# A selective-scan stage: the side work of a pair placed anew over its 16 slots, softplus in four parts, B products on another bank

### What is the reference?

```python
for i in range(2):                        # _block, with rmsnorm(x) as its input
    xz = x @ in_w.T; xb, z = split(xz)
    xb = silu(causal_conv(xb, 4 taps) + cb)
    dt, Bm, Cm = split(xb @ xp_w.T, [8, 16, 16])
    delta = softplus(dt @ dtw.T + dtb)
    dA = exp(delta[..., None] * -exp(a_log))
    mi = delta[..., None] * Bm[:, :, None, :] * xb[..., None]
    # over time: v = 0.6 v + mi;  h = dA h + v;  y = sum over states of h * C
    y = (y + dp * xb) * silu(z)
    x = x + y @ ow.T
```

### What does the change do?

- TensorE: the first three convolution taps move to slot 15 of the pair before and all others to slots 0 and 1; the dt and C product goes from slot 5 to 3, the dt products from 6 to 5, the gate products from 9 and 12 to 8 and 10, the mean square from 13 to 12. The B products go from slot 5 to 7, and into `bank_y` in place of `front[1]`. The state sums are divided anew over slots 9 to 15.
- ScalarE: inner sigmoids from slots 1 and 3 to 0 and 1, the copies from 5 to 3 (dt, C) and 8 (B), softplus from 6 and 8 to 5 and 6, gate sigmoids from 10 and 13 to 9 and 11; squares, rstd and decays are moved too.
- VectorE: softplus is issued in four parts (`log1p_factors`, `log1p`, `make_delta`, `make_u`) over slots 6 to 9; the second half has buffers of its own, in `sz` and `u`. Gated outputs and inner silus go from slots 2 and 3 to 1 and 2, the residual from 6 to 5, gate silus from 11 and 14 to 10 and 12. A sum of states is issued ahead of the carry, not behind it.
- GpSimd: one of the decay copies is issued ahead of the product with C.

With `PE_FROM = (0, 0)` the same eight tiles are summed by VectorE as before. What each instruction computes, its shape and the number of instructions stay as they were.

```diff
+PE_FROM = (0, 0)
+VECTOR_TILES = [k for k in range(UN) if k // ET >= HC or k // ET < PE_FROM[k % ET]]
...
-            mask, log = sg[0], sg[1]
+            def log1p_buffers(i, et):
+                if et == 0:
+                    return line[:, :], quad[:, :], sg[0][:, :], sg[1][:, :]
+                return sz[i % 2][:, 0, :], sz[i % 2][:, 1, :], u[i % 2][:, 0, :], u[i % 2][:, 1, :]
...
                     def b_products(i):
                         pe.wait_ge(s_xb, i * ET + ET)
+                        if i >= 2:
+                            pe.wait_ge(s_res, i - 1)
...
-                                mm = pe.matmul(front[1][0:CH, k * NS:(k + 1) * NS], xb[i % 2][:, et, k * CH:(k + 1) * CH],
+                                mm = pe.matmul(bank_y[0:CH, k * NS:(k + 1) * NS], xb[i % 2][:, et, k * CH:(k + 1) * CH],
...
                     def dt_product(i, et):
-                        pe.wait_ge(s_xpc, i * 3 + 2 + et)
+                        pe.wait_ge(s_xpc, i * 3 + 2)
...
                     def gate_product(i, et):
-                        pe.wait_ge(s_delta, i * ET + et + 1)
+                        pe.wait_ge(s_sd, (i * ET + et) * 2 + 1)
... TensorE, the order of issue
-                    summed = {9: (0, 4), 10: (4, 8), 11: (8, 14), 12: (14, 16), 13: (16, 21), 14: (21, 25), 15: (25, 32)}
+                    inner_taps(1, 0, 0, 3)
+                    summed = {9: (0, 7), 10: (7, 9), 11: (9, 15), 12: (15, 18), 13: (18, 25), 14: (25, 29), 15: (29, 32)}
...
                             if more and k == 0:
-                                inner_taps(n, 0, 0, 2)
+                                inner_taps(n, 0, 3, 4)
+                                inner_taps(n, 1, 0, 1)
                             if more and k == 1:
-                                inner_taps(n, 0, 2, 4)
-                                inner_taps(n, 1, 0, 1)
-                            if more and k == 2:
-                                inner_taps(n, 1, 1, 3)
+                                inner_taps(n, 1, 1, 4)
                             if more and k == 3:
-                                inner_taps(n, 1, 3, 4)
+                                dt_c_product(n)
                             if i and k == 4:
                                 out_product(i - 1)
                             if more and k == 5:
-                                dt_c_product(n)
-                                b_products(n)
-                            if more and k == 6:
                                 dt_product(n, 0)
                                 dt_product(n, 1)
-                            if more and k == 9:
+                            if more and k == 7:
+                                b_products(n)
+                            if more and k == 8:
                                 gate_product(n, 0)
-                            if more and k == 12:
+                            if more and k == 10:
                                 gate_product(n, 1)
+                            if i + 2 < PAIRS and k == 12:
+                                mean_square(i + 2)
...
+                            if i + 2 < PAIRS and k == 15:
+                                inner_taps(i + 2, 0, 0, 3)
... ScalarE, softplus
-                        if i * ET + et:
-                            act.wait_ge(s_delta, i * ET + et)
+                        if et == 0 and i:
+                            act.wait_ge(s_delta, i * ET - 1)
+                        elif i >= 2:
+                            act.wait_ge(s_op, i - 1)
... ScalarE, the order of issue
-                            if more and k in (1, 3):
-                                inner_sigmoid(n, k // 2)
-                            if more and k == 5:
-                                copy_x_products(n)
+                            if more and k == 0:
+                                inner_sigmoid(n, 0)
+                            if more and k == 1:
+                                inner_sigmoid(n, 1)
+                            if more and k == 3:
+                                copy_dt_c(n)
...
-                            if more and k in (6, 8):
-                                softplus(n, (k - 6) // 2)
-                            if more and k == 10:
+                            if more and k == 5:
+                                softplus(n, 0)
+                            if more and k == 6:
+                                softplus(n, 1)
+                            if more and k == 8:
+                                copy_b(n)
... VectorE, the order of issue behind the scan
-                            if i and k in (2, 3):
-                                gated_output(i - 1, k - 2)
-                            if more and k in (7, 9):
-                                log1p_factors(n, (k - 7) // 2)
-                            if more and k in (8, 10):
-                                delta_and_u(n, (k - 8) // 2)
...
+                            if k - ET in VECTOR_TILES:
+                                reduce_states(i, k - ET)
+                            if i and k < ET:
+                                reduce_states(i - 1, UN - ET + k)
... the carry for the next chunk, then
+                            if i and k in (1, 2):
+                                gated_output(i - 1, k - 1)
+                            if more and k in (1, 2):
+                                inner_silu(n, k - 1)
+                            if i and k == 5:
+                                residual(i - 1)
+                            if more and k == 6:
+                                log1p_factors(n, 0)
+                            if more and k == 7:
+                                log1p(n, 0)
+                                make_delta(n, 0)
+                                log1p_factors(n, 1)
+                            if more and k == 8:
+                                log1p(n, 1)
+                                make_delta(n, 1)
+                            if more and k == 9:
+                                make_u(n, 0)
+                                make_u(n, 1)
+                            if more and k in (10, 12):
+                                gate_silu(n, (k - 10) // 2)
```

More of the change, by code:

```diff
@@ L620, in build @@
             h = [sb(f"h{k}", [128, NS, CH]) for k in range(HR)]
-            hcp = sb("hc_for_pe", [128, ET, HC, NS, CH])
+            hcp = [sb(f"hc_for_pe{et}", [128, HC - PE_FROM[et], NS, CH]) for et in range(ET)]
             hcd = [sb(f"hc_for_vector{k}", [128, CH, NS]) for k in range(2)]
@@ L636, in build, with vector_turn @@
             dtr, csb, zeros = dtc[0:R, :], dtc[32:32 + NS, :], dtc[CH:CH + NS, 0:EI]
-            mask, log = sg[0], sg[1]
             gate_sig_of = (quad, sg[0])
+            def log1p_buffers(i, et):
+                if et == 0:
+                    return line[:, :], quad[:, :], sg[0][:, :], sg[1][:, :]
+                return sz[i % 2][:, 0, :], sz[i % 2][:, 1, :], u[i % 2][:, 0, :], u[i % 2][:, 1, :]
+            def vector_turn(i, k):
+                return i * len(VECTOR_TILES) + VECTOR_TILES.index(k)
             room = decay[:, 1, :, :, :, :].rearrange("p e c n t -> p (e c n t)")
@@ L825, in sum_states @@
                                 pe.wait_ge(s_hc, i * UN + UN // 2 - 1 + et)
-                                if et == 0 and i:
+                                if et == 0 and i + 1 < PAIRS:
+                                    pe.wait_ge(s_xpc, (i + 1) * 3 + 3)
+                                elif et == 0:
                                     pe.wait_ge(s_res, i)
-                            mm = pe.matmul(ps_y[et], ident[:, :], hcp[:, et, :, n, :], start=(n == 0), stop=(n == NS - 1))
+                            mm = pe.matmul(ps_y[et][:, PE_FROM[et] * CH:HL], ident[:, :], hcp[et][:, :, n, :], start=(n == 0), stop=(n == NS - 1))
                             if n == NS - 1:
@@ L909, in squares @@
                         if i:
-                            act.wait_ge(s_delta, i * ET)
+                            act.wait_ge(s_delta, i * ET - 1)
                         if i >= NB:
@@ L931, in gate_sigmoid @@
                         if et == 0:
-                            act.wait_ge(s_r, i * ET + ET)
+                            act.wait_ge(s_r, i * ET + 1)
                         else:
-                            act.wait_ge(s_delta, i * ET + ET)
+                            act.wait_ge(s_delta, i * ET + 1)
                         dst = gate_sig_of[et][:, :]
@@ L938, in gate_sigmoid, with copy_dt_c @@
                         act.activation(dst, dst, ACT.Exp, scale=-1.0).then_inc(s_zsig, 1)
-                    def copy_x_products(i):
+                    def copy_dt_c(i):
                         act.wait_ge(s_dc, i + 1)
@@ L945, in copy_x_products, with copy_b @@
                         act.activation(csb, front[0][32:32 + NS, :], ACT.Copy).then_inc(s_xpc, 1)
+                    def copy_b(i):
                         act.wait_ge(s_bp, i + 1)
```

(123 more changed lines are left out.)

4 lines of the change are left out of this document (removed).

### What did one profiled run look like?

How to read it: one execution, slowest core, us unless ns; L and a number is a source line. 1 busy time by engine, 2 the same in 40 slices (tenths; PEclk the granted TensorE clock), 3 DMA queues, 4 the chain that set the end, 5 groups by cost and what they waited for, 6 DMA issues and landing times. The chain is left out here.

```text
span 1121.6 us, 11344 instructions
## 1 busy us (share of the span) xinstructions
PE 1037.4 (92%) x3344; PEld 589.0 (53%) x3344; DVE 743.1 (66%) x1075; ACT 732.8 (65%) x1424; POOL 613.7 (55%) x454
## 2 busy tenths in 40 slices
PE   7999999874999999999999999999999579999998
PEld 3458888531455354363463453553544334478886
DVE  5634444532679689689697797796896847244444
ACT  5568898577766567466666666665751035688886
POOL 0354444231758758668667487587587500644443
PEclk9999999985979789699699698797879869999999
DMA  6220211310102111111112111111112042102020
GB/s 193 76 76 1 86 43 52 94 60 0 58 38 75 49 48 57 57 54 60 50 45 74 41 57 58 38 75 45 50 56 101 12 152 76 54 23 86 1 95 10
DMA packets 28413, 66.65 MB, mean 59 GB/s; under 512 B 5344, under 2 KB 5600, under 8 KB 28096
## 3 DMA queue, kind: packets, MB, share of 16 engines
q1 hardware_dynamic: 28352, 65.92, 17.2%
HBM read 63.42 MB, written 2.49 MB: 59 GB/s over the span
## 5 line engine op out<-in xcount | busy, mean ns | idle before, releaser
L1236 DVE TENSOR_TENSOR_SCAN h<-decay,ps_m 128x1024 f32<-128x1024 f32 x128 | 292.5, 2285 | 8.6 <-PE ps_m L817 4.2
L817 PE MATMUL ps_m<-g,su 80*128 80x512 f32 x512 | 291.1, 701 | 4.9 <-DVE h L1236 4.9
L973 ACT ACTIVATE decay<-delta,aneg 128x256 f32<-128x256 f32 x512 | 213.3, 496 | 0.9
L437 POOL TENSOR_TENSOR hidden_low_f<-hidden_f,hidden_high_f 128x512 fp32r<-128x512 f32 x96 | 123.8, 1290 | 164.0 <-ACT hidden_f L397 164.0
L1094 POOL TENSOR_TENSOR hc_for_vector<-h,cb 128x1024 f32<-128x1024 f32 x64 | 152.4, 2381 | 108.2 <-DVE u L1165 78.9
L1094 POOL TENSOR_TENSOR hc_for_pe<-h,cb 128x1024 f32<-128x1024 f32 x64 | 150.3, 2349 | 70.3 <-DVE carry_in L1254 37.8
L817 PEld LDWEIGHTS ps_m<-g,su 80*128 80x128 f32 x512 | 105.9, 219 | 139.9 <-issue 129.8
L535 DVE TENSOR_TENSOR hidden_low_f<-ps_f,hidden_high_f 128x512 fp32r<-128x512 f32 x96 | 66.4, 692 | 141.0 <-ACT ps_f L394 140.7
L1066 POOL TENSOR_TENSOR g<-kern,bt 64x512 f32<-64x512 f32 x128 | 136.3, 1066 | 15.9 <-ACT bt L947 14.1
L828 PE MATMUL ps_m<-hc_for_pe,ident 128*128 128x256 f32 x512 | 131.7, 407 | 0.0
L828 PEld LDWEIGHTS ps_m<-hc_for_pe,ident 128*128 128x128 f32 x512 | 106.4, 208 | 44.5 <-issue 31.2
(11 more groups left out here) (139 smaller groups left out, 1586.0 us busy)
## 6 DMA issues: line engine op xcount, KB each, us to landing
cb<-c_scratch SPq DMA_DIRECT2D x64, 512.0 KB, 3.5
gates_spread_f<-g_scratch SPq DMA_DIRECT2D x64, 256.0 KB, 4.7
w_f<-in_w SPq DMA_DIRECT2D x32, 256.0 KB, 6.0
x_res<-in_x SPq DMA_DIRECT2D x4, 256.0 KB, 3.5
x_scratch<-x_res SPq DMA_DIRECT2D x4, 256.0 KB, 4.6
decay<-in_conv_w SPq DMA_DIRECT2D x1, 1024.0 KB, 7.8
decay<-x_scratch SPq DMA_DIRECT2D x1, 1024.0 KB, 6.4
out_x<-a SPq DMA_DIRECT2D x4, 256.0 KB, 5.2
```

The source lines that it names most:

```text
L437: pool.tensor_tensor(hl[:, q % RING, :], hf[:, q % RING, :], hh[:, q % RING, :].bitcast(F32), ALU.subtract)\
L817: mm = pe.matmul(ps[:, 2 * et + b, :], su[c % 2][:, et * 128:(et + 1) * 128], g[c % 2][:, b * NS // 2:(b + 1) * NS // 2, :], start=True, s ...
L973: act.activation(decay[:, half, et, :, n, :], delta[:, et, half * HL:(half + 1) * HL].rearrange("p (c t) -> p c t", t=CH), ACT.Exp, scale= ...
L1236: dve.tensor_tensor_scan(h[un % HR][:, :, :].rearrange("p n t -> p (n t)"), decay[:, half, et, ch, :, :].rearrange("p n t -> p (n t)"), ps ...
```

### How fast was the old version?

| what | before |
|---|---|
| time, median of 3 | 1124.26 us (1124.22 to 1125.22) |
| profiled execution, its own time and span | 1123.43 us, 1121.6 us |
| TensorE matmul busy (share of span) | 1037.4 us (92%) |
| VectorE busy | 743.1 us (66%) |
| ScalarE busy | 732.8 us (65%) |
| GpSimd busy | 613.7 us (55%) |
| scans, L1236 | 128, 2285 ns each, 292.5 us in all |
| matmuls of v, L817 | 512, 701 ns each, 291.1 us in all |
| products with C, L1094 | 64 at 2381 ns and 64 at 2349 ns |

### What did the forecast say?

VectorE was taken to bound the scan stage: 66 us a pair without waits for v, plus about 2 us of GpSimd's pace and 2 to 3 us of waits, about 70.5 us; seven pairs save 56 us, giving 1068 us (1040 to 1106).

### Did it help?

New time over old: 1.0481, so slower.

The change made the kernel slower: 1178.74 us median (1172.75 to 1183.8) against 1124.24 us, a ratio of 1.0481 (95% interval 1.045 to 1.0511), or 54.5 us more. The profiled execution took 1172.75 us.

The account below looks back on a forecast made before the run.

Parts of the forecast that it names:

- The change removes no work: Scan stage: the change only takes away waits and moves work; about 8 us less a pair, 56 us over seven pairs.
- The waits for v would fall from 12.4 us a pair to 2 or 3: VectorE, slots 4 to 9: waits for v of 12.4 us a pair shrink, 2 to 3 us left behind slot 3's product.
- So v need not be late: TensorE, scan stage: four matmuls of v take 1.88 us at best, less than a scan of 2.29 us.
- The forecast risk: TensorE leaves slot 3 at low clock, runs late four short slots: 2 us more a pair, 1138 us; slower: chance 0.10.
- VectorE did set the pace: Scan stage: VectorE is busy 64.4 us of a steady pair of about 78.5 us, GpSimd 55.6 us.
- The softplus wait of ScalarE: ScalarE loses 5.8 us a pair as the second softplus waits for the first one's buffers; the change takes this away.

### Why was the prediction wrong?

**Main cause.** The change moved VectorE's instructions with two SBUF operands from ahead of the carry to behind it, and the carry is what GpSimd's product with C waits for. So the two engines, which had run these in turn, now met, and VectorE's instructions stood until GpSimd's were done. The skip sum (dp times the inner activation, added to the sum of states) went from 514 to 2426 ns, the predicated copy from 736 to about 2440, the gating (the product with silu(z)) from 692 to 1414, delta from 692 to 1380, u from 691 to 1778. That is 84.9 us more on the engine that sets the pace, with 14.5 us given back by shorter carries. It is shown from three sides. With the order put back in the changed kernel, it took 1119.03 us. With the order kept and GpSimd made to wait in five slots of a pair, it took 1115.05 us. With that order alone put into the kernel before, it took 1190.01 us, more than the changed kernel's 1178.74.

The Trainium skill has this rule, in SBUF — State Buffer, section "Who interferes with whom": a VectorE instruction with two SBUF inputs contends with a GpSimd instruction that reads SBUF, while one with at most one SBUF input, outside the modes that use both ports, does not. By the section "SBUF: two separate sides" of that page of the Trainium skill, whichever starts first keeps the other out for its whole length. The traces agree with both: the skip sum with a PSUM operand kept its 0.47 us (471 against 457 ns on average), and the inner silu, with PSUM as one source, its 750 ns beside GpSimd's product; and where the softplus factors, with two SBUF operands, started 0.21 us ahead of GpSimd's product, they kept their 0.69 us and the product took 2.69 us in place of some 2.35.

**"The change removes no work" and only moves it.** This is the step that failed. The instructions were the same in number and shape, so I carried their durations over from the trace of before. Those durations were measured where GpSimd was held back by the carry. The place of these calls ahead of the carry was what held it back, and I read that place as free. My list of the change names only their new slots; that they also went behind the carry stands in its diff alone.

**The waits for v would fall from 12.4 us a pair to 2 or 3.** This was too hopeful, and it is a second failure, of size. With the contention nearly taken out, by GpSimd's added waits, the kernel was only 1% faster than before, and a pair took 76.5 us where 70.5 had been forecast. Between 300 and 870 us the waits were these, first of VectorE in the kernel before, then in the changed kernel with GpSimd's added waits:

```profile
DVE ps_m L1274 <- PE ps_m L817: 87.8, 37, 3.8
```

```profile
DVE ps_m L1331 <- PE ps_m L828: 63.8, 35, 4.6
DVE h L1287 <- issue: 14.0, 6, 2.9
DVE carry_in L1300 <- POOL decay L1104: 10.5, 8, 1.6
```

24 us of waits for v went, and 24.5 us of new waits came, so in sum none went; the 10 us that were gained are near the 7.9 us by which VectorE was less busy than before (735.2 against 743.1). With the contention removed the other way, by the order put back ahead of the carry, the waits for v were 84.8 us, hardly less than before. The scan of slot 0 now waits, since v of the next pair stands behind state sums and three convolution taps on TensorE: in that trace v ends at 588.62 us and the scan starts at 588.72, after 1.88 us of waiting. The carry of slot 7 waits for a decay copy that GpSimd now issues a slot later; the change moves this copy from slot 6 to 7, besides two others that it puts ahead of the product with C.

**"So v need not be late."** I compared four matmuls of v at full clock (1.88 us) with one scan (2.29 us) and left out the rest of TensorE's list. The trace of before showed TensorE busy 74.47 of 78 us in a pair at a mean granted clock of 0.87. That is no proof of a full engine, since ends of matmuls are modelled, but it left little room for catching up. With GpSimd's waits added, TensorE stood about 3 us a pair ahead of the dt and C product and then ran at half clock. Filling that standstill, with the first half of the product issued four times, cut the waits for v in slots 3 and 4 from 6.5 to 2.0 us and left the time where it was (1115.58 against 1115.05 us): the half clock came two slots later, and the waits of slots 3 to 7 stayed at 7.8 us. What brings that stretch at half clock was not settled, and so neither was what keeps v late.

**The forecast risk** (TensorE leaves its wait ahead of the dt and C product in slot 3 at a low clock and then runs late) did happen: four matmuls of v in 3.78 us after the wait, at a granted clock of 0.50, and VectorE waiting up to 4.7 us for them. But it was not the cause of the loss. In sum the waits for v were shorter than before, 62.1 against 90.6 us.

**What was right:** VectorE did set the pace, since 68.6 us more of its busy time came with 54.5 us more of time. The softplus wait of ScalarE on the first half's buffers is gone from the waits, although ScalarE now waits for delta elsewhere, ahead of the decays (25.5 us from 300 to 900 us in the changed kernel). The wait for v fell by a third, from 90.6 to 62.1 us. How much of that is a gain of the change is not shown: VectorE itself was slower in this kernel, and with the order put back the waits for v were nearly those of before. All of it is small beside the growth of VectorE's busy time, from 743.1 to 811.7 us.

### What carries over to other kernels?

Before moving an instruction of VectorE with two SBUF operands, look at what GpSimd does in the place it leaves and in the place it goes to: its duration in the trace holds only for that neighbour. A semaphore that GpSimd waits for (here the carry) is a good fence, and work that must not meet GpSimd belongs ahead of it, or GpSimd is made to wait; an instruction with one of its two operands in PSUM needed neither here. When a profile after a reordering shows an engine busier with the same instructions, compare mean durations by group before looking at any wait.

### What did the hardware show that was not expected?

- The standstill is counted as busy time, not as a wait: the skip sum shows 2.41 us busy and no idle time ahead of it, so the table of waits says nothing of the largest loss in this kernel.
- It goes both ways: GpSimd's kernel of B took 1135 ns on average in the changed kernel and 1066 before, and single ones took 1.50 us, started while a predicated copy of VectorE ran (487.24, the copy from 485.48 to 487.86). The kernel before had such a one too (1.49 us at 476.42, behind the softplus factors).
- The predicated copy and the sum with a scalar from a pointer are held up like the plain sum of two tensors. The scan, with one operand in PSUM, is not: 2286 ns against 2285.
- TensorE's clock fell to the lower of its two levels (1.2 of 2.4 GHz) without a standstill just ahead of it: with the wait filled up, it had issued the dt and C product, v, the output product, v and the dt products, with one gap of 0.60 us, at a granted clock of 1.00 from 523 to 530 us. Then it ran eight matmuls of v in 7.20 us, where four take 1.88 us at full clock; from 532 to 539 us the granted clock was 0.50. The kernel before shows the same stretch, eight matmuls of v in 7.20 us from 464.67 at 0.50, with the last gap that the trace lists, 1.95 us, ahead of 446.70. What makes it fall there was not tried.
